# A graph-attention kernel on eight cores: the fallback path rewritten on the transposed layout, and ScalarE's Sqrt table load moved behind its last words

**Trace summary.** How to read it: one execution, slowest core, us unless ns; L and a number is a source line. 1 busy time by engine, 2 the same in 40 slices (tenths; PEclk the granted TensorE clock), 3 DMA queues, 4 the chain that set the end, 5 groups by cost and what they waited for, 6 DMA issues and landing times.

```text
span 48.0 us, 836 instructions; the slowest of 8 cores (47.2 to 48.0 us)
## 1 busy us (share of the span) xinstructions
PE 27.6 (57%) x289; PEld 22.3 (46%) x289; DVE 33.1 (69%) x71; ACT 29.1 (60%) x45; POOL 34.2 (71%) x52
## 2 busy tenths in 40 slices
PE   0280359706990000399996999998989999000000
PEld 0240314004990000399995999995766677000000
DVE  0000397995929994929969906989999996799700
ACT  0950049900289989699999999975996001424700
POOL 3999999999984999999999999997200000486000
PEclk9999999999999999999999999999999999999655
DMA  0399779694899999999989999965300000000030
GB/s 0 55 303 242 198 184 300 246 232 160 300 392 416 382 355 348 327 355 321 348 314 321 293 259 310 304 263 213 128 3 14 0 0 0 0 20 0 20 105 4
DMA packets 2168, 9.65 MB, mean 201 GB/s; under 512 B 241, under 2 KB 370, under 8 KB 1522
## 3 DMA queue, kind: packets, MB, share of 16 engines
q1 hardware_dynamic: 2160, 9.57, 64.6%
q10 hardware_dynamic: 2, 0.00, 0.0%
HBM read 9.44 MB, written 0.13 MB: 199 GB/s over the span
## 4 chain that ended last, share of the span: by engine, by line
DMA 53%; SPq 13%; PE 10%; DVE 6%; ACT 6%; issue 3%; POOL 2%; ACTq 1%; DVEq 0%
DMA adj<-adj_t 53%; SPq L272 11%; PE acc L325 6%; ACT word L390 4%; PE acc L328 3%; SPq L270 2%; DVE adj L472 2%; DVE both L525 1%; POOL total L257 1%; DVE mean_var L543 1%; DVE z L534 1%; ACT res L455 1%; DVE z_stats L539 1%; POOL eps_den L696 1%; ACT below L443 1%
## 5 line engine op out<-in xcount | busy, mean ns | idle before, releaser
L472 DVE SCALAR_TENSOR_TENSOR adj<-early,nd,word 128x512 f32<-128x512 f32 x32 | 21.8, 744 | 4.9 <-ACT word L390 4.7
L325 PE MATMUL acc<-g,adj 128*128 128x130 f16 x128 | 18.3, 236 | 6.5 <-POOL g L640 6.0
L390 ACT ACTIVATE word<-adj 128x1024 uint8<-128x1024 int32 (+2 forms) x12 | 15.7, 1336 | 5.1 <-DMA adj<-adj_t 5.1
L328 PE MATMUL acc<-g,adj 128*128 128x130 f16 x128 | 18.2, 235 | 0.0
L325 PEld LDWEIGHTS acc<-g,adj 128*128 128x128 fp8e4 x128 | 13.3, 106 | 8.7 <-issue 6.2
L328 PEld LDWEIGHTS acc<-g,adj 128*128 128x128 fp8e4 x128 | 13.6, 106 | 0.0
L640 POOL TENSOR_TENSOR g<-g 128x520 f16<-128x520 f32 x8 | 8.9, 1140 | 0.0
L671 POOL TENSOR_TENSOR g<-xs,g 128x512 f32<-128x512 f32 x8 | 8.3, 1062 | 0.6 <-ACT g L418 0.6
L252 POOL MEMSET word<- 128x2048 f32 x4 | 7.0, 1794 | 0.0
L484 DVE TENSOR_TENSOR x_a<-xs,acc 128x512 f32<-128x512 f32 x4 | 2.6, 684 | 5.9 <-DMA xs<-x_all 5.9
L257 POOL TENSOR_TENSOR total<-both 128x65 f32<-128x65 f32 x3 | 0.9, 295 | 7.4 <-DVE both L525 7.4
(11 more groups left out here) (65 smaller groups left out, 29.1 us busy)
## 6 DMA issues: line engine op xcount, KB each, us to landing
adj<-adj_t SPq DMA_DIRECT2D x5, 1024.0 KB, 20.0
adj<-adj_t SPq DMA_DIRECT2D x5, 512.0 KB, 12.6
xs<-x_all SPq DMA_DIRECT2D x2, 512.0 KB, 6.0
adj<-adj_t SPq DMA_DIRECT2D x2, 256.0 KB, 26.2
out<-res SPq DMA_DIRECT2D x1, 128.0 KB, 2.2
a_row<-a ACTq DMA_DIRECT2D x1, 0.5 KB
```

The lines of the kernel that those rows point to most:

```text
L325: nc.tensor.matmul(acc[:, t, 0:2 * W], lanes[:, b, ABOVE_LANE, rows], g[:, 0, b, :, :].rearrange("p h w -> p (h w)"), start=(b == 0), stop ...
L328: return nc.tensor.matmul(acc[:, t, 2 * W:4 * W], lanes[:, b, BELOW_LANE, rows], g[:, 1, b, :, :].rearrange("p h w -> p (h w)"), start=Fal ...
L390: nc.scalar.activation(edge[:, chunk_blocks(c), :], adj[:, chunk_blocks(c), :], ACT.Sign)\
L472: nc.vector.scalar_tensor_tensor(out=code[:, b, :], in0=p_srep, scalar=nd[:, b:b + 1], in1=word[:, b, :], op0=ALU.is_gt, op1=ALU.add).then ...
```

**Starting point.**

- measured, median of 3: 49.86 us (49.54 to 50.52)
- profiled execution: 50.29 us
- its span, slowest core / all cores: 48.0 us / 47.2 to 48.0 us
- TensorE busy (matmul): 27.6 us
- VectorE busy: 33.1 us
- ScalarE busy: 29.1 us
- GpSimd busy: 34.2 us
- moved by DMA, mean rate: 9.65 MB, 201 GB/s

**Reference program.**

```python
def _layernorm(x, axis=-1, eps=1e-05):
    m = jnp.mean(x, axis=axis, keepdims=True)
    v = jnp.var(x, axis=axis, keepdims=True)
    return (x - m) / jnp.sqrt(v + eps)

# x: (4096, 64) float32; adj: (4096, 4096) int32, 1 with probability 0.00195312; L0_gnn_a: (128, 1) float32
def reference(x, adj, L0_gnn_a):
    def _L0_gnn_ref(h, adj, a):
        D = 64
        NEG_INF = -9000000000000000.0
        LEAKY_SLOPE = 0.01
        a1 = a[:D, 0]
        a2 = a[D:, 0]
        src = h @ a1
        dst = h @ a2
        e = src[:, None] + dst[None, :]
        e = jnp.where(e > 0, e, LEAKY_SLOPE * e)
        e = jnp.where(adj > 0, e, NEG_INF)
        attention = jax.nn.softmax(e, axis=1)
        h_prime = attention @ h
        return h_prime
    x = _layernorm(x + _L0_gnn_ref(x, adj, L0_gnn_a), axis=-1)
    return x
```

**Change tried.** "root" moves in ACT_ORDER from between the high parts of quarter 2 and the words of chunk 6 to behind the words of chunk 11; the rest of the order is as it was. The general path reads the transposed edges again through the same 12 transfers, keeps scores with neighbours on partitions, takes the maximum over partitions by turning it on TensorE, and sums with 32 matmuls; the input `adj_rows` is gone, as are its loop and the code that fed it. The loads of the fast path are the same, now issued by a helper function. On the fast path nothing else changes. The diff, with the general path's VectorE code cut:

```diff
@@ -48,9 +48,10 @@

-ACT_ORDER = [("ratio", 0), ("edges", 2), ("high", (0, 0)), ("high", (0, 1)), ("edges", 3), ("s", 0), ("edges", 4),
-             ("high", (1, 0)), ("high", (1, 1)), ("edges", 5), ("high", (2, 0)), ("high", (2, 1)), ("root", 0), ("edges", 6),
-             ("high", (3, 0)), ("high", (3, 1)), ("edges", 7), ("edges", 8), ("edges", 9), ("edges", 10), ("edges", 11)]
+ACT_ORDER = [("ratio", 0), ("edges", 2), ("high", (0, 0)), ("high", (0, 1)), ("edges", 3), ("s", 0),
+             ("edges", 4), ("high", (1, 0)), ("high", (1, 1)), ("edges", 5), ("high", (2, 0)), ("high", (2, 1)),
+             ("edges", 6), ("high", (3, 0)), ("high", (3, 1)), ("edges", 7), ("edges", 8), ("edges", 9), ("edges", 10),
+             ("edges", 11), ("root", 0)]
 G_ORDER = [("scale", (0, 0)), ("scale", (0, 1)), ("low", (0, 0)), ("low", (0, 1)), ("scale", (1, 0)), ("scale", (1, 1)),
            ("scale", (2, 0)), ("scale", (2, 1)), ("low", (1, 0)), ("low", (1, 1)), ("scale", (3, 0)), ("scale", (3, 1)),
            ("low", (2, 0)), ("low", (2, 1)), ("low", (3, 0)), ("low", (3, 1))]
@@ -77,14 +78,13 @@
 ROW_STEP = {step: n + 1 for n, step in enumerate(x for x in ROW_ORDER if x[0] not in ("sum", "add", "res"))}


-def gat_layernorm(nc, x_all, adj_t, a, adj_rows, out):
+def gat_layernorm(nc, x_all, adj_t, a, out):

     NB, D = x_all.shape[0] * x_all.shape[2], x_all.shape[3]
     N = P * NB
-    HALF = N // 2
-    R = adj_rows.shape[0]
+    R = adj_t.shape[0] // N
     T = R // P
     W = D + 1
     BANK = 512
@@ -150,13 +150,16 @@
         res = sb("res", [P, T, D], F32)


-        gadj, ge, gt, d_all = (adj[:, k * (NB // 4):(k + 1) * (NB // 4), :].rearrange("p b i -> p (b i)")
-                               for k in range(4))
-        ge, gt, d_all = ge.bitcast(F32), gt.bitcast(F32), d_all.bitcast(F32)
-        gen_rep = zero_sq[0:D, :]
-        gxt = g32.rearrange("p w b d -> p (w b d)")[0:D, 0:BANK]
-        gv = sb("gv", [P, 10], F32)
-        gy = sb("gy", [P, 3, D], F32)
+
+        scratch = word.bitcast(F32).rearrange("p b i -> p (b i)")
+        g_score, g_mask = (scratch[:, k * (NB // XQ) * R:(k + 1) * (NB // XQ) * R].rearrange("p (b i) -> p b i", i=R)
+                           for k in range(2))
+        g_diag = scratch[:, 0:R]
+        g_turned = scratch[0:W, R:2 * R]
+        g_x = g32[:, 0, :, :]
+        g_max = sb("g_max", [P, R], F32)
+        g_row = sb("g_row", [P, 6, T], F32)
+        g_y = sb("g_y", [P, 3, T, D], F32)
         gres = sb("gres", [P, T, D], F32)

         acc = pb("acc", [P, T, BANK], F32)
...
@@ -265,12 +272,15 @@

         @block.sync
         def _(sp):
+            def load_chunk(c, done):
+                sp.dma_start(adj[:, chunk_blocks(c), :], adj_t[FIRST[c] * P * R:FIRST[c + 1] * P * R]
+                             .rearrange("(p b i) -> p b i", p=P, i=R)).then_inc(done, 16)
+
             for h in range(XH):
                 half = slice(h * (NB // XH), (h + 1) * (NB // XH))
                 sp.dma_start(xs[:, half, :], x_all[h]).then_inc(x_loaded[h], 16)
             for c in range(len(CHUNKS)):
-                sp.dma_start(adj[:, chunk_blocks(c), :], adj_t[FIRST[c] * P * R:FIRST[c + 1] * P * R]
-                             .rearrange("(p b i) -> p b i", p=P, i=R)).then_inc(adj_loaded[c], 16)
+                load_chunk(c, adj_loaded[c])

             sp.wait_ge(flag_ready, 1)
             is_general = sp.value_load(flag[0:1, 0:1], min_val=0, max_val=1)
@@ -279,14 +289,9 @@
             sp.dma_start(out, res[:, :, :]).then_inc(res_stored, 16)
             sp.wait_ge(res_stored, 16)
             with sp.If(is_general > 0):
-                for t in range(T):
-                    if t >= 1:
-
-                        sp.wait_ge(gen_summed, t)
-                    else:
-
-                        sp.wait_ge(products_done, T)
-                    sp.dma_start(gadj, adj_rows[t * P:(t + 1) * P, :]).then_inc(gen_loaded, 16)
+                sp.wait_ge(products_done, T)
+                for c in range(len(CHUNKS)):
+                    load_chunk(c, gen_loaded)
                 sp.wait_ge(gen_res, T)
                 sp.dma_start(out, gres[:, :, :]).then_inc(gen_stored, 16)
                 sp.wait_ge(gen_stored, 16)
@@ -347,35 +352,21 @@
                         nc.tensor.matmul(acc[:, t, 2 * W:3 * W], tiny[:, :], mean_rows[:, :],
                                          start=False, stop=False, skip_group_check=True)
             with general(pe):
-                nc.tensor.matmul(early[0:D, 0, 0:P], a_row[:, D:2 * D], ones[0:1, :], start=True, stop=True).then_inc(gen_a, 1)
-                pe.wait_ge(gen_ready, 1)
-                for k in range(N // BANK):
-                    if k >= 1:
-                        pe.wait_ge(gen_copied_d, 2 * k)
-                    for i in range(BANK // P):
-                        last = nc.tensor.transpose(early[0:D, 0, i * P:(i + 1) * P], xs[:, k * (BANK // P) + i, :],
-                                                   ident[:, :])
-                    last.then_inc(gen_xt, 1)
-                    pe.wait_ge(gen_copied_d, 2 * k + 1)
-                    nc.tensor.matmul(early[:, 1, :], gen_rep, gxt, start=True, stop=True).then_inc(gen_d, 1)
-                pe.wait_ge(gen_copied_d, 2 * (N // BANK))
-                weights = ge.rearrange("p (j b) -> p b j", b=NB)
+                pe.wait_ge(gen_masked, 1)
                 for t in range(T):
-                    pe.wait_ge(gen_weights, t + 1)
-                    for h in range(2):
-                        if t >= 1 or h >= 1:
-                            pe.wait_ge(gen_copied, t * 2 + h)
-                        for k in range(NB // 2):
-                            last = nc.tensor.transpose(early.rearrange("p k n -> p (k n)")[:, k * P:(k + 1) * P],
-                                                       weights[:, h * (NB // 2) + k, :], ident[:, :])
-                        last.then_inc(gen_turned, 1)
-                    pe.wait_ge(gen_copied, (t + 1) * 2)
-                    if t >= 1:
-                        pe.wait_ge(gen_res, t)
-                    for b in range(NB):
-                        last = nc.tensor.matmul(acc[:, 0, 0:D], gt[:, b * P:(b + 1) * P], xs[:, b, :],
-                                                start=(b == 0), stop=(b == NB - 1))
-                    last.then_inc(gen_summed, 1)
+                    last = nc.tensor.transpose(gp_max[:, t, :], g_max[:, t * P:(t + 1) * P], ident[:, :])
+                last.then_inc(gen_max_turned, 1)
+                pe.wait_ge(gen_diag_ready, T)
+                nc.tensor.matmul(gp_spread, ones[:, :], g_diag, start=True, stop=True).then_inc(gen_spread, 1)
+                pe.wait_ge(gen_x_ready, 2)
+                pe.wait_ge(gen_weights, 1)
+                for b in range(NB):
+                    last = nc.tensor.matmul(gp_sums, g_x[:, b, :], code[:, b, :], start=(b == 0), stop=(b == NB - 1))
+                last.then_inc(gen_summed, 1)
+                pe.wait_ge(gen_copied, 1)
+                for t in range(T):
+                    last = nc.tensor.transpose(gp_rows[:, t, :], g_turned[:, t * P:(t + 1) * P], ident[0:W, 0:W])
+                last.then_inc(gen_turned, 1)


         @block.scalar
@@ -403,8 +394,8 @@

             def squares(h):
                 act.wait_ge(x_loaded[h], 16)
-                nc.scalar.activation(x_squares[:, h * (NB // 2) * D:(h + 1) * (NB // 2) * D],
-                                     xs[:, h * (NB // 2):(h + 1) * (NB // 2), :].rearrange("p b d -> p (b d)"),
+                nc.scalar.activation(x_squares[:, h * (NB // XH) * D:(h + 1) * (NB // XH) * D],
+                                     xs[:, h * (NB // XH):(h + 1) * (NB // XH), :].rearrange("p b d -> p (b d)"),
                                      ACT.Square, accum_out=sums_sq[:, h:h + 1]).then_inc(squares_ready, 1)

             act.wait_ge(own_turned, 1)
@@ -456,12 +447,10 @@
                                      scale=rstd[:, t:t + 1]).then_inc(res_by_act, 1)

             with general(act):
-                for t in range(T):
-                    act.wait_ge(gen_masked, t + 1)
-                    nc.scalar.activation(ge, ge, ACT.Exp, bias=gv[:, 2:3], scale=1.0,
-                                         accum_out=gv[:, 3:4]).then_inc(gen_weights, 1)
-                    act.wait_ge(gen_var, t + 1)
-                    nc.scalar.activation(gv[:, 8:9], gv[:, 7:8], ACT.Sqrt).then_inc(gen_dev, 1)
+                act.wait_ge(gen_shifted, 1)
+                nc.scalar.activation(code[:, :, :], code[:, :, :], ACT.Exp).then_inc(gen_weights, 1)
+                act.wait_ge(gen_var, 1)
+                nc.scalar.activation(g_row[:, 3, :], g_row[:, 2, :], ACT.Sqrt).then_inc(gen_dev, 1)


         @block.vector
...
@@ -588,39 +564,48 @@
                     ins.then_inc(gen_step, 1)
                     dve.wait_ge(gen_step, chain[0])

+                dve.wait_ge(gen_loaded, 16 * len(CHUNKS))
+                for q in range(XQ):
```

(75 more changed lines are left out.)

**After the run.** New time over old: 0.962, so faster.

The kernel after takes 48.18 us, median of 4 (47.67 to 48.97), against 50.08 us for the kernel before (49.54 to 50.52). The ratio is 0.962, 95% interval 0.957 to 0.968: 1.9 us less. The profiled execution took 48.2 us; its cores span 45.4 to 46.0 us, those of the kernel before 47.2 to 48.0 us.

A forecast was written before the change was run, and what follows sets the result against it. The slowest core, mostly bound by its transfers, was taken to set the time: 0 gained there, about 0.7 us on core 5, nothing from the general path. Counting 0.25 us off 49.86 gave 49.6 us, range 48.8 to 50.3 us.

The forecast's parts named there:

- the general path is branched over and its change takes nothing from the span: General path: runs only when the flag is 1, so the shorter path and missing second input array gain nothing.
- the table load leaves the path and costs nothing behind the last words: ScalarE: Sqrt and its table load, 1.28 + 0.20 us, move into 3.79 us of idle time before the products end.
- the slowest core is bound by a chunk of edges that lands at 32.9 us and gains 0: VectorE at block 24: served just in time at 34.88 us, so starting 1.3 us earlier still ends at 40.3 us.
- The wait that was forecast: VectorE ahead of block 24: started 1.3 us earlier, it would idle until that chunk's words are ready.
- 0.7 us can be gained on a core whose transfers are early: Core 5: words run unbroken to 32.75 us, VectorE is ready for block 24 at 33.5 us; gain about 0.7 us.
- The sum: Core 5's gain of about 0.7 us: words unbroken to 32.75 us against VectorE ready at 28.12 + 5.4 = 33.5 us.
- the missing array could move the others in memory and cost 1.3 us: Input chunks: land about 1.3 us later, time 51.1 us; strongest way to slower, slower by over 2% given 0.08.

**Why the prediction was wrong.**

**The main cause.** The time fell by 1.9 us (ratio 0.962), against 0.3 us predicted, and half of it or more came from code that is never run: with a shorter general path on TensorE, the final store no longer meets a late fetch of instructions and lands in 1.7 to 1.9 us instead of 2.2 to 3.3. The rest came from ScalarE's order. With the new general path and the second input array gone, ScalarE's order unchanged, the kernel took 49.03 us against 50.05 (0.980, 1.0 us). With the moved table load alone it took 49.74 us, 0.3 us less by the medians and 0.7 us by the ratio of 0.987. The product of the two ratios, 0.967, is within the interval of the whole.

**That the general path is branched over and its change takes nothing from the span: the step that failed first, by about 1 us.** The judgement was right about execution, no instruction of that path runs, and wrong about fetching. In the kernel before a second late 16 KB packet of instructions comes on queue q8 as the kernel stores its result: on core 7 at 45.22 us, for 1.11 us. Fifteen DMA engines have finished their share of the 128 KB by 45.60 us; the sixteenth sends its 8 KB at 46.32 to 47.05 us, right behind that packet, and the store needs all sixteen. On the 32 recorded cores where an instruction packet met the store, the 16th share was complete 0.33 to 1.49 us behind the 15th; on the 24 where none did, 0.01 to 0.03 us. The 16th share follows the packet closely: on the 24 cores where the packet had 16 KB, the last completion write ended 0.67 to 0.72 us behind the packet's end, wherever that lay between 44.5 and 46.4 us. The store took 2.2 to 3.3 us from issue to landing on the eight cores, and 1.7 to 1.9 us in the kernel after, where the second packet is missing. Giving TensorE back its old number of unrun matmuls (297 instead of 41) in the kernel after brought the packet and the slow store back, 2.3 to 2.8 us, and 49.15 us; putting the second input array back did not, 1.7 to 1.8 us and 48.51 us. So the cause of the second packet and of the slow store is the number of TensorE's instructions behind its last product.

The Trainium skill bears on this. "Runtime: NRT & Kernel Launch", Instruction fetch mechanics, says that a sequencer streams its code by its own DMA queue in blocks of 16 KiB, mostly hidden, and that a taken branch can force a fetch at its target; the q8 packets here are of that size, those of q14 have 8 KB, and the hidden fetch was not free where it met a short store. "DMA: Bandwidth & Descriptors", Queues, rings and completion order, says that a DMA engine takes turns between its queues packet by packet; the trace agrees as far as it goes, since it names no engine: the held share starts as the instruction packet ends (46.32 and 46.33 us on core 7). The same page, Why a DMA increments its semaphore by 16 and not by 1, says that each engine adds its own one behind its data, and this trace agrees: 15 completion writes by 45.60 us, the 16th at 47.05 us.

**That the table load leaves the path and costs nothing behind the last words: right.** It ran at 35.08 us on core 2, with 2.27 us of idle time left behind it.

**That the slowest core is bound by a chunk of edges that lands at 32.9 us and gains 0, so that the whole counts 0.25 us: the step that failed for ScalarE's order.** The moved load gave 0.3 to 0.7 us by itself, and with it VectorE's last byte pattern ended at 38.02 to 38.74 us on the eight cores instead of 38.96 to 40.24. The late chunk was a matter of one execution: there SyncE's issue of the transfers took 11.04 us on core 2 and 7.1 to 9.7 us on the others, and the chunk landed at 32.3 to 32.8 us on cores 0, 2 and 6 and at 30.3 to 31.6 us on the other five. With the same order of ScalarE and the new general path, all eight cores ended their patterns at 38.96 to 39.01 us, none held up by a transfer, and in the kernel after the chunk landed at 31.1 us on core 2 itself. The wait that was forecast is real but seldom: on 5 of the 32 recorded cores with the moved load VectorE waited more than 0.3 us ahead of block 24 (0.37 to 1.47 us). Nor was the late chunk the only thing that made a core slow: core 7 of the kernel before, whose patterns ended early, at 38.97 us, spanned 47.9 us against core 2's 48.0, for its store took 3.3 us. A single execution's worst core was read as a bound of the kernel.

**That 0.7 us can be gained on a core whose transfers are early: right in kind, too small.** Core 5's patterns end 0.94 us sooner. The sum took it that the words of blocks 24 to 27 would still end at 32.75 us, but that time too was ScalarE's own queue, moved by the table load: they start at 30.48 us now. It is not the whole 1.48 us of the load, since the words of blocks 20 to 23 now come behind the high part of a quarter of the features, which needs GpSimd's scaling, and that ends at 27.5 us. VectorE waits 0.69 us there.

**That the missing array could move the others in memory and cost 1.3 us: did not happen.** With it back the loads and the store were as fast. A cost of a few tenths, either way, stays open: 0.972 with the array against 0.962 without, in runs made apart.

**What stays open.** Which event makes the second late q8 packet come is not in the trace, nor how many unrun instructions it takes. It starts 5.2 to 6.6 us behind VectorE's last byte pattern on all 32 cores that have it, and the store is issued 5.2 us behind it in every kernel but the one in which the store was held back. The single cost of each half is not sharp either: on one chip the medians give the path 1.0 us with the old order and the order 0.3 us with the old path, while giving TensorE its 256 matmuls back cost 0.6 us. That the packet itself holds up the share is read from how closely they follow one another, since no run had the old kernel's store without one. An attempt to part them, by holding the old kernel's store back 3.7 us, left the q8 packet where it was and let the store meet another fetch, of 8 KB on q14 at 49.36 us; it again took 2.3 to 2.7 us. There the share was on three cores late already before that packet's recorded start, so a packet's own time does not tell the whole of what holds a share.

**What to carry to other kernels.**

Code that is never run can cost time: with 297 unrun matmuls behind TensorE's last product a 16 KB packet of instructions met the final store, with 41 it did not, and the store waits for the slowest of its 16 shares. Keep such a path short on TensorE, and when a store's time to landing differs between kernels that store the same bytes, look for instruction packets in its window. Read the wait that binds on several cores and executions before calling it the bound, and when a load leaves an engine's queue, move everything behind it in that queue too, until another engine's result stops it.

**What the hardware showed beyond that.**

A 128 KB store without an instruction packet beside it landed in 1.7 to 1.9 us on every core of three kernels; with a 16 KB one (0.9 to 1.4 us long) it took 2.2 to 3.4 us, and with an 8 KB one (0.3 to 0.7 us long) 2.3 to 2.7 us. Behind a 16 KB packet the held share is also slower and not only late: its 8 KB were complete 0.67 to 0.72 us behind the packet's end on 24 cores, and 0.34 to 0.41 us behind the end of an 8 KB packet on 8 cores. The last 8 KB instruction packet came 1.5 to 1.8 us behind the last instruction on all 48 cores of six kernels, at 49.37 us on core 0 of the kernel before and at 46.85 us on core 0 of the kernel after. With the store held back it came 1.6 to 1.9 us ahead of the last instruction, and 1.1 to 1.6 us behind the store's issue.
